# Last expert stage: from slot buffers in memory to gathered token rows and outputs added onto the residual rows in memory

### What is the reference?

```python
def _L3_ffn_ref(x, W1, b1, W2, b2, W3, b3, Wg, bg):
    gate_weights = jax.nn.softmax(jnp.einsum('bsd,dn->bsn', x, Wg) + bg, axis=-1)   # NE = 8
    topv, topi = jax.lax.top_k(gate_weights, TOPK)                                  # TOPK = 2
    h = gelu(jnp.einsum('bsd,ndh->nbsh', x, W1) + b1[:, None, None, :])             # D = 256, H = 512
    h = gelu(jnp.einsum('nbsh,nhf->nbsf', h, W2) + b2[:, None, None, :])
    eo = jnp.einsum('nbsf,nfd->nbsd', h, W3) + b3[:, None, None, :]
    comb = jnp.sum(jax.nn.one_hot(topi, NE, dtype=x.dtype) * topv[..., None], axis=-2)
    return jnp.einsum('nbsd,bsn->bsd', eo, comb)
...
x = x + _L3_ffn_ref(_L3_cond_ref(x, cond_2048, ...), ...)
```

### Which lines change?

The slots of a tile are turned into two lists on the chip: for each slot the token that it takes (m.taken), and the row to which its output goes (m.given). VectorE makes one-hot rows, and TensorE multiplies them in 32 products that add up in one bank, token and share together. The token rows and the residual rows are turned round and stored into rows_in and rows_out in memory. In phase_moe3 GpSimd gathers the rows of each tile with an indirect DMA, VectorE scales the output by the share of its slot, and GpSimd adds it with an indirect DMA onto rows_out, one tile after the other; empty slots go to 128 rows behind. Four DMAs then copy rows_out to the output. phase_sum3 is gone. Five of the eight loads of W3 are issued at the start of phase_send3, and TensorE waits for all eight only at its second tile. The diff, cut to its core:

```diff
-    m.slot_in = dram("slot_inputs", (SLOT_TILES * P, D), FP32)
-    m.slot_out = dram("slot_outputs", (SLOT_TILES * P, D), FP32)
+    m.rows_in = dram("rows_in", (N, D), FP32)
+    m.rows_out = dram("rows_out", (N + P, D), FP32)
...
     phase_send3, block.sync:
+            for e in range(EARLY):
+                sp.dma_start(m.e3_w3[:, e], w.L3_ffn_W3[e].rearrange("(k p) n -> p k n", p=P)).then_inc(m.ld_e3_w3, 16)
...
+            for i in range(NSUB):
+                sp.wait_ge(s.turned_out, i + 1)
+                sp.dma_start(m.rows_in[i * P:(i + 1) * P, :], ytok[i]).then_inc(s.stored, 16)
+            for i in range(NSUB):
+                sp.wait_ge(s.turned_out, NSUB + i + 1)
+                sp.dma_start(m.rows_out[i * P:(i + 1) * P, :], xtok[i]).then_inc(s.stored, 16)
...
     phase_send3, block.tensor:
+            turn(pe, xT, NSUB)
+            for n in range(TOP3 * NSUB):
+                j, i = n // NSUB, n % NSUB
+                pe.wait_ge(s.marked, j + 1)
+                pe.wait_ge(s.hot, n + 1)
+                nc.tensor.matmul(listed[:, 0:2 * SLOT_TILES], hot[n % HOT], marked[j][:, i].rearrange("p a t -> p (a t)"),
+                                 start=n == 0, stop=n == TOP3 * NSUB - 1).then_inc(s.listed, 1)
...
     phase_send3, block.vector:
+            for j in range(TOP3):
+                v.tensor_tensor(marked[j][:, :, 0, :], tile_number.unsqueeze(1).to_broadcast([P, NSUB, SLOT_TILES]),
+                                by_tile(tile_at[:, j, :]), ALU.is_equal).then_inc(s.equal, 1)
...
+                v.tensor_tensor(marked[j][:, :, 1, :], marked[j][:, :, 0, :], by_tile(share[:, j, :]), ALU.mult).then_inc(s.share, 1)
+                dve.wait_ge(s.share, j + 1)
+                v.tensor_tensor(marked[j][:, :, 0, :], marked[j][:, :, 0, :], by_tile(token), ALU.mult).then_inc(s.marked, 1)
+                for i in range(NSUB):
+                    n = j * NSUB + i
+                    wait(dve, s.listed, n - HOT + 1)
+                    v.tensor_scalar(hot[n % HOT], spot, place[:, j, i:i + 1], None, ALU.is_equal).then_inc(s.hot, 1)
...
     phase_send3, block.gpsimd:
-            for i in range(NSUB):
-                for j in range(TOP3):
-                    pool.indirect_dma_start(out=m.slot_in, ...).then_inc(s.sent, 16)
-            pool.wait_ge(s.sent, 16 * TOP3 * NSUB)
...
     phase_moe3:
+    def scatter(pool, t):
+        pool.wait_ge(s.out, t + 1)
+        if t:
+            pool.wait_ge(added[(t - 1) % 2], 16 * ((t - 1) // 2 + 1))
+        pool.indirect_dma_start(out=m.rows_out, out_offset=bass.IndirectOffsetOnAxis(
+            ap=m.given[:, t:t + 1].bitcast(U32), axis=0), in_=o[t % 2], in_offset=None, bounds_check=N + P - 1,
+            compute_op=ALU.add).then_inc(added[t % 2], 16)
...
+            def gather(t):
+                pool.indirect_dma_start(out=x[t % 2], out_offset=None, in_=m.rows_in, in_offset=bass.IndirectOffsetOnAxis(
+                    ap=m.taken[:, t:t + 1].bitcast(U32), axis=0), bounds_check=N - 1).then_inc(ld_x[t % 2], 16)
+            gather(0)
+            gather(1)
+            pool.wait_ge(m.rest_zeroed, 32)
+            for t in range(SLOT_TILES):
+                if t + 2 < SLOT_TILES:
+                    pool.wait_ge(s.x_turned, t + 1)
+                    gather(t + 2)
+                if t >= 2:
+                    scatter(pool, t - 2)
+            scatter(pool, SLOT_TILES - 2)
+            scatter(pool, SLOT_TILES - 1)
...
+            for p in range(2):
+                sp.wait_ge(added[p], 16 * ((SLOT_TILES + 1 - p) // 2))
+            for n in range(NT):
+                sp.dma_start(flat[n * TILE:(n + 1) * TILE, :], m.rows_out[n * TILE:(n + 1) * TILE, :]).then_inc(s.copied, 16)
...
-                    v.tensor_copy(o[p], DOWN[:, 0:D]).then_inc(s.out, 1)
+                    v.tensor_scalar(o[p], DOWN[:, 0:D], m.slot_share[:, bass.ds(i - 2, 1)], None, ALU.mult).then_inc(s.out, 1)
...
-        phase_send3(nc, m, w, m.xa)
-        phase_moe3(nc, m)
-        phase_sum3(nc, m, m.xb, out)
+        phase_send3(nc, m, w, m.xa, m.xb)
+        phase_moe3(nc, m, out)
```

More of the change, by code:

```diff
@@ L2053, in expert3_buffers @@
     m.e3_w1_tile, m.e3_w2_tile = c(KD, H3), c(HC, H3)
-    front = carver(m.arena, WL2)
-    m.ytok = [(front if i < 10 else c)(D) for i in range(NSUB)]
     assert M3_W1 + KD * E3 * H3 <= TAIL_AT
     c = carver(m.arena, m.const_end)
-    m.slot = [c(NSUB).bitcast(I32) for _ in range(TOP3)]
-    m.share = [c(NSUB) for _ in range(TOP3)]
+    m.taken, m.given = (c(SLOT_TILES).bitcast(I32) for _ in range(2))
+    m.slot_share = c(SLOT_TILES)
     m.tile_expert = c(SLOT_TILES, parts=1).bitcast(I32)
@@ L2066, in slots3, with zero_rest3 @@
     dram = lambda name, shape, dtype: nc.dram_tensor(name, shape, dtype, kind="Internal").ap()
-    m.slot_in = dram("slot_inputs", (SLOT_TILES * P, D), FP32)
-    m.slot_out = dram("slot_outputs", (SLOT_TILES * P, D), FP32)
+    m.rows_in = dram("rows_in", (N, D), FP32)
+    m.rows_out = dram("rows_out", (N + P, D), FP32)
     m.bias3_dram = dram("bias3_parts", (3, E3, BIAS3), BF16)
-def zero_slots3(m, sp):
-    m.slots_zeroed = m.sem("slots_zeroed")
+def zero_rest3(m, sp):
+    m.rest_zeroed = m.sem("rest_zeroed")
     for h in range(KD):
-        sp.dma_start(m.slot_in.rearrange("(j p) d -> p j d", p=P)[:, :, h * P:(h + 1) * P],
-                     m.zeros.unsqueeze(1).to_broadcast([P, SLOT_TILES, P])).then_inc(m.slots_zeroed, 16)
+        sp.dma_start(m.rows_out[N:, h * P:(h + 1) * P], m.zeros).then_inc(m.rest_zeroed, 16)
 def load_experts3(nc, m, w, sp):
@@ L2085, in load_experts3, with phase_send3 @@
         sp.dma_start(m.e3_w2[:, e], w.L3_ffn_W2[e].rearrange("(k p) n -> p k n", p=P)).then_inc(m.ld_e3_w2, 16)
-def phase_send3(nc, m, w, yT):
+def phase_send3(nc, m, w, yT, xT):
     sem, bank = m.sem, m.bank
-    c = carver(m.arena, M3_W3)
+    EARLY = E3 - 3
+    c = carver(m.arena, XA)
+    xtok = [c(D) for _ in range(NSUB)]
+    c = carver(m.arena, WL2)
+    marked = [c(NSUB, 2, SLOT_TILES) for _ in range(TOP3)]
+    assert c.place[0] <= M3_W3
+    c = carver(m.arena, TAIL_AT + E3 * BIAS3 // 2)
+    ytok = [c(D) for _ in range(NSUB)]
+    HOT = 5
+    hot = [c(P) for _ in range(HOT)]
+    counts = SLOT_TILES + P + NSUB + 1
+    count_int = c(counts).bitcast(I32)
+    count = c(counts)
+    place, spread_place, tile_at = (c(TOP3, NSUB) for _ in range(3))
+    empty = c(SLOT_TILES)
+    bsrc = c(BIAS3, parts=E3)
+    rest = [c(BIAS3, parts=E3), bsrc]
+    c = carver(m.arena, M3_W3 + EARLY * H3 // P * D)
+    part = [c(BIAS3, dtype=BF16, parts=E3) for _ in range(3)]
     wg, bg = c(KD, E3), c(E3)
     before = c(P)
-    bsrc = c(BIAS3, parts=E3)
-    part = [c(BIAS3, dtype=BF16, parts=E3) for _ in range(3)]
-    rest = [c(BIAS3, parts=E3), bsrc]
     pair = [NSUB, E3]
@@ L2103, in phase_send3 @@
     fill, tiles, ends0, ends1, ends2, base = (c(E3) for _ in range(6))
-    number = c(SLOT_TILES, parts=1)
+    share = c(TOP3, NSUB)
     passed = c(SLOT_TILES, E3, parts=1)
     ids = [c(SLOT_TILES, parts=1) for _ in range(2)]
-    number_int = c(SLOT_TILES, parts=1).bitcast(I32)
+    tile_number, spot, token = count[:, 0:SLOT_TILES], count[:, SLOT_TILES:SLOT_TILES + P], count[:, SLOT_TILES + P:counts - 1]
+    beyond = count[:, counts - 1:counts]
+    listed = bank[7]
     products = bank[0][:, 0:NSUB * E3].rearrange("p (i e) -> p i e", i=NSUB)
@@ L2111, in phase_send3 @@
     (s.ld, s.ld_bias, s.products, s.logits, s.split, s.split_out, s.split_in, s.made, s.turned, s.turned_out, s.counted, s.step, s.int,
-     s.sent) = (
+     s.stored, s.equal, s.share, s.marked, s.hot, s.listed) = (
         sem("send3_" + k) for k in (
             "ld", "ld_bias", "products", "logits", "split", "split_stored", "split_loaded", "made", "turned", "turned_out", "counted",
-            "step", "integers", "sent"))
+            "step", "integers", "rows_stored", "equal", "share", "marked", "hot", "listed"))
     r = router(nc, m, 0, logits, E3, TOP3, c, 1.0, False, s.logits)
@@ L2119, in phase_send3, with turn @@
     by_expert = lambda v: v.unsqueeze(1).to_broadcast([P, NSUB, E3])
+    by_tile = lambda v: v.unsqueeze(2).to_broadcast([P, NSUB, SLOT_TILES])
+    def turn(pe, v, at):
+        for i in range(at, at + NSUB):
+            wait(pe, s.turned_out, i - 3)
+            for k in range(KD):
+                last = nc.tensor.transpose(bank[1 + i % 4][:, k * P:(k + 1) * P], v[:, k, (i - at) * P:(i - at + 1) * P], m.ident)
+            last.then_inc(s.turned, 1)
     with nc.Block() as block:
@@ L2132, in _ @@
             sp.dma_start(m.bias3, m.bias3_dram).then_inc(s.split_in, 16)
-            sp.wait_ge(s.int, TOP3 + 2)
-            for e in range(E3):
+            for i in range(NSUB):
[4 more added lines that the diff above has]
+                sp.dma_start(m.rows_out[i * P:(i + 1) * P, :], xtok[i]).then_inc(s.stored, 16)
+            sp.wait_ge(s.int, 1)
+            sp.wait_ge(s.marked, TOP3)
+            for e in range(EARLY, E3):
```

(114 more changed lines are left out.)

### What does the profiler show before the change?

One profiled execution on the slowest core, in us unless ns is written; L12 is line 12 of the kernel. 1 busy time (PEld: TensorE's weight loads), 2 busy tenths in 40 slices (PEclk: granted clock), 3 DMA queues, 4 the chain that ended last, 5 costly groups with the idle time before them and its releaser, 6 DMA issues. The chain is left out here.

```text
span 2197.7 us, 29279 instructions
## 1 busy us (share of the span) xinstructions
PE 1843.4 (84%) x9904; PEld 1282.7 (58%) x9920; DVE 1213.8 (55%) x2717; ACT 747.1 (34%) x1761; POOL 66.0 (3%) x81
## 2 busy tenths in 40 slices
PE   1788789999668988989599999999979935999992
PEld 1333334456437877877286766666634334999991
DVE  6677744456566666766776666666634221333332
ACT  1255511444312434444253444334422211322220
POOL 0000000000000000000000000000000032000005
PEclk7899955999867999999799999999989956999996
DMA  5000000000414211211400000000061031111103
GB/s 149 29 1 1 1 0 16 8 1 1 141 32 156 58 47 37 61 38 29 131 1 1 1 1 0 0 0 1 1 219 49 1 118 53 33 33 33 36 29 120
DMA packets 65378, 91.66 MB, mean 42 GB/s; under 512 B 4866, under 2 KB 44424, under 8 KB 65015
## 3 DMA queue, kind: packets, MB, share of 16 engines
q1 hardware_dynamic: 61682, 81.83, 12.4%
q0 software_dynamic: 3072, 8.39, 1.2%
q10 hardware_dynamic: 532, 0.25, 0.1%
HBM read 73.44 MB, written 17.02 MB: 41 GB/s over the span
## 5 line engine op out<-in xcount | busy, mean ns | idle before, releaser
L1125 PE MATMUL bank<-tail_parts 128*128 128x512 f32 x2592 | 622.4, 398 | 49.0 <-DVE tail_parts L1532 17.3
L1125 PEld LDWEIGHTS bank<-tail_parts 128*128 128x128 f32 x2592 | 487.0, 191 | 164.3 <-issue 46.9
L1116 ACT ACTIVATE tail_parts<-arena 128x512 fp32r<-128x512 f32 (+1 forms) x241 | 125.4, 554 | 177.5 <-DVE arena L1547 138.8
L2394 ACT ACTIVATE arena<-bank,arena 128x128 f32<-128x128 f32 x312 | 89.3, 369 | 210.7 <-PE bank L2368 108.0
L2368 PE MATMUL bank<-arena,tail_experts 128*128 128x128 f32 x1248 | 146.8, 276 | 0.0
L2368 PEld LDWEIGHTS bank<-arena,tail_experts 128*128 128x128 f32 x1248 | 143.7, 193 | 0.1
L1749 PE MATMUL bank<-arena 128*128 128x512 f32 x256 | 126.9, 622 | 8.6 <-DVE arena L1894 8.6
L1823 ACT ACTIVATE arena<-bank 32x128 f32<-32x128 f32 x256 | 68.8, 269 | 163.8 <-PE bank L1775 159.0
L396 PE MATMUL bank<-arena 128*64 128x384 f32 x512 | 98.0, 503 | 29.4 <-ACT arena L401 29.4
L1809 ACT ACTIVATE arena<-bank,arena 128x512 f32<-128x512 f32 x128 | 87.9, 689 | 59.0 <-PE bank L1125 54.1
L2418 DVE COPY tail_experts<-arena 128x2048 f32 x39 | 47.9, 1227 | 108.6 <-PE bank L2368 108.6
(11 more groups left out here) (316 smaller groups left out, 2552.7 us busy)
## 6 DMA issues: line engine op xcount, KB each, us to landing
arena<-router_weights SPq DMA_DIRECT2D x32, 512.0 KB, 4.9
arena<-in_L_ffn_W_dram SPq DMA_DIRECT2D x16, 512.0 KB, 11.2
arena<-in_L_ffn_W_dram SPq DMA_DIRECT2D x8, 1024.0 KB
arena<-in_L_cond_qkv_w_dram SPq DMA_DIRECT2D x1, 6144.0 KB, 23.1
slot_inputs<-arena SPq DMA_DIRECT2D x2, 2496.0 KB, 18.1
arena<-slot_inputs SPq DMA_DIRECT2D x39, 128.0 KB, 2.0
slot_outputs<-arena SPq DMA_DIRECT2D x39, 128.0 KB, 1.7
arena<-in_x_dram SPq DMA_DIRECT2D x2, 1024.0 KB, 11.3
```

The costliest lines, as they stand in the source:

```text
L1116: return nc.scalar.activation(high, x, ACT.Copy) if by_act else nc.vector.tensor_copy(high, x)
L1125: last = nc.tensor.matmul(to, w(a, k), x(b, k), start=start and k == 0 and i == 0, stop=stop and k == chunks - 1 and i == 2)
L2394: nc.scalar.activation(to[:, a, :], of[:, a * P:(a + 1) * P], ACT.Gelu, bias=m.biasB[:, bass.ds(e * HC + (at + a), 1)]).then_inc(out, 1)
```

### What were the times without the change?

| what | us |
|---|---|
| time, median of three | 2194.19 |
| the profiled execution, its own time | 2199.55 |
| its span in the trace | 2197.7 |
| PE busy in the span | 1843.4 |
| DVE busy in the span | 1213.8 |
| ACT busy in the span | 747.1 |
| POOL busy in the span | 66.0 |

### What was expected?

Two DMA-issue chains on GpSimd, with a TensorE-bound loop between them, were taken to bound the time where the change acts. 2194 less 26 at the front and 30 at the end gave 2138 us, range 2118 to 2163.

### Faster or slower?

Faster: a run takes 2.7% less time than it did.

The kernel after takes 2135.81 us (median of four runs, 2135.27 to 2139.31), against 2195.32 us before (four runs, 2193.82 to 2200.81): a ratio of 0.973, with a 95% interval of 0.9712 to 0.9748. That is 59.5 us less. The profiled execution took 2135.27 us, and its span, from the first to the last instruction, is 2133.5 us. The profiled execution of the kernel before took 2199.55 us, 4.2 above the median of its four runs, so the two traces lie 64.2 us apart and not 59.5.

The account below looks back on a forecast made before the run.

Parts of the forecast that it names:

- The two chains: DMA issues on GpSimd, 32 scatters in phase_send3 and 32 gathers in phase_sum3, were said to bound the time around the loop.
- Front: In phase_send3, lists replace the scatters; first rows reach TensorE at about 1812 us instead of 1837.7, 26 us less.
- the 32 one-hot products: Small products pacing the one-hot tiles in phase_send3, estimated at 0.3 us each, 10 us together.
- The marks: Made by VectorE in phase_send3 in place of the scatters, estimated at 5 us.
- W3 loads: Stores and loads of W3 were said to run beside the work in phase_send3.
- Loop: Over 39 tiles, GpSimd issues about 2.6 of 7.7 us per tile; the loop stays with TensorE at 310 us.
- the way to a loss: In the loop, 9 us adds make tiles over 10.3 us, giving 2240 us; chance of slower by over 0.3%: 0.08.
- End: After the loop, phase_sum3 (50 us) gives way to two last adds and a copy, some 30 us less.
- The last adds: At the end, the last two adds run one behind the other, about 6 us.
- the copy of 2 MB from memory to memory: At the end, about 13 us at an assumed 190 GB/s, with its landing.

### Why was the prediction right?

The main cause of the 59.5 us: two series of 32 indirect DMAs, which GpSimd issued one after the other while TensorE stood still or nearly so, are gone, and what took their place either is shorter or runs while TensorE is busy with the experts. With the new front alone (token lists and gathers, old sum phase) the kernel took 2171.11 us, with the new end alone (adds in memory, old scatters) 2161.89, against 2197.42 before: 26.3 and 35.5 us, which add up to 61.8. The times alone leave some 10 us of play in each gain, but the traces agree: the new front alone brought the first rows 53.8 us after the router's first matmul instead of 77.9 and left the end at 49.3 us, and the new end alone brought the end from 49.5 to 15.7 us and left the front at 78.6.

The prediction was 2138 us, from 26 us less at the front and 30 less at the end, with the loop unchanged. The two chains and the loop that TensorE sets were the right mechanism; two terms had the wrong size, and one counted a stretch twice.

- Front, predicted 26 us less, measured 24.2. The term that missed is the 32 one-hot products: 0.3 us each was assumed, from no row, and 0.44 measured, so 14.2 us instead of 10. They ran at a granted clock of 0.50, the lower level of 1.2 GHz; no run has them at the upper one. The marks were taken at 5 us and took VectorE 4.8, most of the second half of them while TensorE was still at the first 16 products. From the finished lists (1806.46) to the first rows (1810.66) it took 4.2 us where 5 were forecast: a gather's issue (1.3) and its landing (2.8) were added up, but the landing is counted from the start of the issue, and from there to TensorE's first rows it was 3.1 us in all.
- W3 loads, predicted to run beside all this at no cost: they do as the change places them. With all eight issued late and waited for at the start, TensorE began 7.5 us after the first gather's issue instead of 3.1, and the kernel took 6.0 us more. That they are early and waited for late is worth that much and not the 24 us.
- Loop, predicted to stay with TensorE at 310 us: 307.7. The add was taken to land in 4 us, an estimate that no row before showed, and landed in 3.8 (median). The prediction had priced the way to a loss: an add that lands in 9 us makes a tile of 10.3 us and a kernel of 2240. With a second add in series, 4.56 and 5.49 us one behind the other, a tile of 7.71 us grew to 9.91 on average and the kernel to 2233.94 us, slower than before. So that warning was the right one, and the single add stays clear of it: within the loop GpSimd's trace shows no wait for an add to land.
- End, predicted 30 us less, measured 34.3. The last adds took 6.2 us from VectorE's last read to the copy's issue, where about 6 were forecast. The term that missed is the copy of 2 MB from memory to memory: 13 us were forecast, at an assumed 190 GB/s that no row before showed, and 8.9 measured from its issue to the end.

The errors had opposite signs, 1.8 us too much at the front and 4.3 too little at the end, so it is partly luck that the median came out within 2.2 us. Of the 64.2 us between the two spans, 2.9 us arose ahead of the phase that was changed. They are not owed to the zeroing of the slot buffer that is gone: with that zeroing put back the router's first matmul came at 1756.5 us, as early as in the changed kernel, and without it, with the W3 loads late, at 1760.0, as late as in the kernel before. Their cause stays open. The loop's 2.8 us arose before the first tile's output, which came 22.0 us after the first rows instead of 24.7, and they go with the granted clock of the loop's first 15 us: 0.80 in the changed kernel, 0.54 in the kernel before. With the new front alone it was 0.57 and the output came after 24.3 us, with the new end alone 0.72 and 23.6. Why the clock rose sooner is not shown.

### What carries over to other kernels?

Indirect DMAs that one engine issues in a long series, at about 1.3 us each here, are a stretch of their own when nothing else can run beside them; turning the index lists round, so that each tile of the main loop has its own gather and its own add, puts them behind the busy engine. Before doing so, add up what one queue must issue and wait for in one turn of the loop, in its order, and compare that with the turn: here 4.5 us for an add in series, with the gather's 1.4 us of issue while the add is under way, fitted into 7.71 us, and two adds in series, at 9.9 us on average, did not. An output that is built up in memory also takes away the phase that joined it, at the price of one copy.

### What did the runs show of the hardware?

An indirect add of 128 rows of 1 KB into memory was issued in 1.58 us and landed after 3.8 (median), against 1.07 and 2.9 for the gather of as many rows; both landings are counted from the start of the issue, since an add that waited for the one before it was issued 4.48 us after it, which is less than 1.55 and 3.8 together. With two adds for each tile the second followed the first after 4.43 to 4.69 us, and in one of 39 tiles after 5.38. The Trainium skill's page "DMA: Bandwidth & Descriptors" (section Rules for kernel authors) says that an accumulating DMA reads its destination and writes it later, and that the earlier one's semaphore must be waited for; no run here let two adds overlap, so none shows what that would do.

With two adds in series for each tile, some adds met a copy of 128x2048 by VectorE that takes 1.23 us alone. The 22 adds whose issue began while the copy was running took 1.69 to 2.60 us to issue instead of 1.56 to 1.58, and the longer the more of the copy was left: 1.69 with 0.25 us left, 2.42 with 0.99 left, 2.60 with 1.17 left. Six that began up to 0.2 us ahead of the copy took 1.56 to 1.57, though the whole copy fell into their issue. The Trainium skill's page "GPSIMD Engine Reference" (section 8. Key points) says that GpSimd shares its SBUF interfaces with VectorE and contends with some of its modes; the trace agrees, at 0.84 us for the meeting with 0.99 us of copy left, though no run here varied the copy's mode.

The copy of 2 MB from memory to memory took 8.9 us from its first issue to the end of the span, that is 236 GB/s written and as much read.
